# Two-layer attention and expert kernel: head transposes in two halves, one clamp per attention, another order of the pieces

## The chip, the cores and the metric

The kernel runs on one Trainium2 chip as one program on 8 cores, each of which computes 2 of the 16 sequences; the cores exchange nothing. The metric is the device time in microseconds of the slowest core. A core has five engines with in-order queues: TensorE (PE), VectorE (DVE), ScalarE (ACT), GpSimd (POOL) and SyncE (SP), which only issues transfers here. They wait for each other by semaphores.

## The reference

Two transformer layers on x of shape (16, 128, 128), each with self-attention, cross-attention to a context of 128 positions, and 8 experts of which the 2 best per position are used. All experts are computed for all positions. Layer 0 (post-norm, biases, ReLU experts, LayerNorm with gain and bias):

```
t2 = _mha(tgt, tgt, tgt, ...);      x = _layernorm(tgt + t2, n1_g, n1_b)
t2 = _mha(x, memory, memory, ...);  x = _layernorm(x + t2, n2_g, n2_b)
t2 = _moe(x, ...);                  x = _layernorm(x + t2, n3_g, n3_b)
```

Layer 1 (pre-norm, RMS norm, integer masks, SiLU experts plus one shared expert):

```
xn = rmsnorm(x, norm1_w);  h = x + mha(xn, xn, xn, tgt_mask, ...)
hn = rmsnorm(h, norm2_w);  h = h + mha(hn, encoder_output, encoder_output, src_mask, ...)
hn = rmsnorm(h, norm3_w);  return h + moe_ffn(hn, ...)
scores = where(mask == 0, -65504, q k^T / sqrt(8));  attn = softmax(scores)     # 16 heads of 8
```

## The kernel before

A core has two batches, b = 0 and 1, and goes through four attentions ("stages" st: layer 0 self and cross, layer 1 self and cross) and two expert blocks (l = 0, 1). The work is cut into named pieces, and one long string `ORDER` lists them as `name.b.st.index` or `name.b.l.expert`. Each engine walks through the whole string and issues the pieces that are its own, so the string sets the order on every engine at once; across engines only the semaphores in the pieces count. TensorE, VectorE, ScalarE and GpSimd take their pieces so:

- TensorE: `kproj`, `qproj` projections of keys, values and queries; `s1` first scores (four groups, used for the row maxima only); `nt` transpose of the row shifts; `s2` second scores, key-major, with the shift inside (four); `mz` sum of the values over blocked keys (stages 2 and 3); `av` attention times values (four); `tk` transposes of the heads to position-major; `hb` transpose of the normalised heads; `op` output projection; `fm` transpose of the normalised rows; `lg` router logits; `h`, `y` first and second product of an expert; `gt`, `b2` the gates' bias term; `w0` to `w3` matmuls on zeros whose result nobody reads, placed in waits (the code calls them `keep_clock`).
- VectorE: `ab` key remainder; `ka` some of the keys scaled by head; `va` values copy; `qa` queries split by head (two scalings); `mx` row maxima (four); `nm` the negated row shift; `sd` one shift row into QB; `ot0` copy of the first two head groups; `cw` weighted blocked sum; `nr` division by the softmax sum (AN, in layer 1 after the sum OW); `rs` residual and the norm's sums; `yn` normalised rows; `ad` expert sum; `hs` SiLU product; `rank`, `gates`; `masks`; `j1`, `j2` the norm between the layers.
- ScalarE: `kh`, `qh`, `qf` copies of the projections; `sc` the other shift row, and at stages 2 and 3 the exponential of CA; `ex` the four exponentials; `ot1` copy of the last two head groups; `at`, `ns` copies after `hb` and `fm`; `hr` expert activation.
- GpSimd: `kc` keys by head; `ql` query remainder; `kb` copy of the keys; `pw` the power -0.5 of a norm; `af` gain and bias; `x0`.

Each batch has four PSUM banks of its own: SC0, SC1, OB, TB. TB takes the queries, the shift rows, the heads' transposes and half of the expert results. The weights are issued by SyncE at the start, in one sequence.

What the change touches: `token_major` (line 499) waits for `ot0` and `ot1` (and at stages 2 and 3 for `cw`) and then issues four transposes. In the layer with masks, `shift` (line 807) follows every `nm` with an instruction that writes CA = min(NM - 65504, 8) for its half of the heads, and ScalarE's `shift_copy` reads both halves after the second.

Of the kernel before, what the change touches and what calls it, by code (L numbers as in the profile page):

```python
# [97 lines left out]
s1.1.0.3 sd.1.0.0 hb.0.0 sc.1.0.0 kproj.0.1 at.0.0 kh.0.1 mx.1.0.3 nm.1.0.1 op.0.0 s2.1.0.0
ex.1.0.0 rs.0.0 w3.0.0 nt.1.0.1 s2.1.0.1 sd.1.0.1 pw.0.0 yn.0.0 va.0.1 sc.1.0.1 av.1.0.0 ex.1.0.1
s2.1.0.2 fm.0.0 ns.0.0 s2.1.0.3 av.1.0.1 ex.1.0.2 qproj.0.1 ab.0.1 ot0.1.0 ex.1.0.3 qh.0.1  # L100
av.1.0.2 av.1.0.3 ot1.1.0 kc.0.1 w1.0.1 qa.0.1 tk.1.0 kb.0.1 qf.0.1 s1.0.1.0 nr.1.0 mx.0.1.0
s1.0.1.1 mx.0.1.1 s1.0.1.2 hb.1.0 w3.1.0 at.1.0 ql.0.1 op.1.0 mx.0.1.2 nm.0.1.0 kproj.1.1
nt.0.1.0 rs.1.0 s1.0.1.3 sd.0.1.0 sc.0.1.0 pw.1.0 w2.0.1 s2.0.1.0 kh.1.1 ex.0.1.0 mx.0.1.3 yn.1.0
nm.0.1.1 af.0.0 s2.0.1.1 fm.1.0 ns.1.0 ab.1.1 nt.0.1.1 w1.1.1 sc.0.1.1 qproj.1.1 sd.0.1.1
ex.0.1.1 s2.0.1.2 s2.0.1.3 av.0.1.0 va.1.1 qh.1.1 ex.0.1.2 av.0.1.1 kc.1.1 qa.1.1 ex.0.1.3
s1.1.1.0 av.0.1.2 av.0.1.3 ot1.0.1 mx.1.1.0 ot0.0.1 s1.1.1.1 s1.1.1.2 tk.0.1 mx.1.1.1 qf.1.1
kb.1.1 s1.1.1.3 nm.1.1.0 nr.0.1 nt.1.1.0 w2.1.1 hb.0.1 at.0.1 mx.1.1.2 ql.1.1 sd.1.1.0 af.1.0
w3.0.1 op.0.1 mx.1.1.3 nm.1.1.1 rs.0.1 sc.1.1.0 s2.1.1.0 ex.1.1.0 pw.0.1 nt.1.1.1 s2.1.1.1
sc.1.1.1 av.1.1.0 sd.1.1.1 ex.1.1.1 yn.0.1 s2.1.1.2 fm.0.1 av.1.1.1 s2.1.1.3 ns.0.1 ex.1.1.2
ex.1.1.3 lg.0.0 h.0.0.0 rank.0.0 av.1.1.2 hr.0.0.0 ot0.1.1 le.0.0 af.0.1 av.1.1.3 ot1.1.1 h.0.0.1  # L110
ib.0 gates.0.0 y.0.0.0 gt.0.0 hr.0.0.1 tk.1.1 ad.0.0.0 nr.1.1 gc.0.0 h.0.0.2 b2.0.0 h.0.0.3
xb.0.0 hr.0.0.2 hb.1.1 y.0.0.1 at.1.1 op.1.1 h.0.0.4 hr.0.0.3 ad.0.0.1 y.0.0.2 rs.1.1 pw.1.1
h.0.0.5 yn.1.1 y.0.0.3 fm.1.1 hr.0.0.4 hr.0.0.5 ad.0.0.2 h.0.0.6 ns.1.1 ad.0.0.3 y.0.0.4 lg.1.0
masks.0 hr.0.0.6 y.0.0.5 h.0.0.7 hr.0.0.7 ad.0.0.4 y.0.0.6 ad.0.0.5 h.1.0.0 rank.1.0 ad.0.0.6
le.1.0 gates.1.0 hr.1.0.0 y.0.0.7 ad.0.0.7 af.1.1 j1.0.0 gt.1.0 h.1.0.1 gc.1.0 y.1.0.0 b2.1.0
# [6 lines left out]
s2.0.2.2 s2.0.2.3 mz.0.2 ex.0.2.2 av.0.2.1 ex.0.2.3 pw.1.2 j2.1.0 av.0.2.2 pw.1.3 av.0.2.3 cw.0.2
yn.1.2 ot1.0.2 fm.1.2 ot0.0.2 ns.1.2 tk.0.2 nr.0.2 kproj.1.2 qproj.1.2 kproj.0.3 kh.1.2 va.1.2
qf.1.2 hb.0.2 qh.1.2 ab.1.2 ka.1.2 at.0.2 op.0.2 qa.1.2 va.0.3 rs.0.2 kc.1.2 ql.1.2 kh.0.3
s1.1.2.0 s1.1.2.1 s1.1.2.2 mx.1.2.0 pw.0.4 mx.1.2.1 yn.0.3 nm.1.2.0 fm.0.3 s1.1.2.3 mx.1.2.2
kb.1.2 nt.1.2.0 ns.0.3 ab.0.3 sc.1.2.0 qproj.0.3 sd.1.2.0 mx.1.2.3 s2.1.2.0 qh.0.3 qa.0.3
nm.1.2.1 s2.1.2.1 ex.1.2.0 kc.0.3 nt.1.2.1 sd.1.2.1 sc.1.2.1 s1.0.3.0 mx.0.3.0 qf.0.3 s1.0.3.1
s2.1.2.2 mx.0.3.1 mz.1.2 s1.0.3.2 ex.1.2.1 ex.1.2.2 s2.1.2.3 nm.0.3.0 ex.1.2.3 nt.0.3.0 s1.0.3.3
sd.0.3.0 cw.1.2 ql.0.3 av.1.2.0 av.1.2.1 av.1.2.2 mx.0.3.2 av.1.2.3 kb.0.3 ot0.1.2 sc.0.3.0
s2.0.3.0 mx.0.3.3 nm.0.3.1 ot1.1.2 tk.1.2 ex.0.3.0 kproj.1.3 nr.1.2 nt.0.3.1 kh.1.3 sd.0.3.1  # L130
s2.0.3.1 sc.0.3.1 ab.1.3 hb.1.2 at.1.2 s2.0.3.2 ex.0.3.1 op.1.2 s2.0.3.3 mz.0.3 rs.1.2 av.0.3.0
av.0.3.1 pw.1.4 ex.0.3.2 av.0.3.2 ex.0.3.3 cw.0.3 yn.1.3 av.0.3.3 ot0.0.3 ot1.0.3 fm.1.3 tk.0.3
ns.1.3 nr.0.3 qproj.1.3 hb.0.3 va.1.3 qf.1.3 qh.1.3 at.0.3 qa.1.3 op.0.3 rs.0.3 kc.1.3 w1.1.3
# [1074 lines left out]
```

## Time and profile before

| | us |
|---|---|
| median of 3 runs | 155.4 (154.94 to 156.11) |
| the profiled execution | 154.76 |
| its span, slowest core | 152.9 |
| spans of the 8 cores | 151.6 to 152.9 |
| busy in the span: PE, DVE, ACT, POOL | 140.4, 103.6, 76.2, 48.7 |
| granted TensorE clock, all cores | 1.000 |

The profile is of one execution on the slowest core, number 7. Its time beside its span is what lies before the first and after the last instruction. A busy TensorE there is one that has an instruction under way, also where this is only a matmul on zeros or the tail of one. The attentions of layer 0 lie at about 5 to 45 us, the experts of layer 0 at 44 to 79, the attentions of layer 1 at 74 to 121 and the experts of layer 1 from 113 to the end; the batches are staggered, so neighbours overlap.

### The profile page before, as it was taken

The page shows a single profiled execution, that of the slowest core. Times are in us where ns is not written, and L with a number is a line of the kernel's source. Part 1 is how long each engine was busy: PE and PEld are TensorE (multiplying, and loading weights), DVE is VectorE, ACT ScalarE, POOL GpSimd, SP SyncE. Part 2 cuts the span into 40 slices and gives each one's busy share as a digit, 9 for nine tenths or more (in the row PEclk, how much of TensorE's full clock was granted, in tenths as well). Part 3 has the DMA queues.
Part 4 walks back from the last instruction along what each step waited for, and adds up shares of the span by engine and source line. Part 5 has one row for each costly group of instructions (what it writes and reads, how often), then busy time and mean ns, then how long its engine had stood idle before and what let it go on. Part 6 is the DMA issues. An engine that isn't in the chain of part 4 may idle for free.

```text
span 152.9 us, 3414 instructions; the slowest of 8 cores (151.6 to 152.9 us)
## 1 busy us (share of the span) xinstructions
PE 140.4 (92%) x1218; PEld 116.6 (76%) x1218; DVE 103.6 (68%) x320; ACT 76.2 (50%) x209; POOL 48.7 (32%) x94
## 2 busy tenths in 40 slices
PE   7879899988999999999999849999699999999993
PEld 1546575574579999999986626797379899999993
DVE  0499785967944358555687698775797477647572
ACT  3554467275377566665537605665237433421420
POOL 4487617482730020112702385606330001000000
PEclk9999999999999999999999999999999999999999
DMA  4999999999940000000000000000000000000001
GB/s 124 156 297 284 244 354 234 314 345 319 330 175 2 0 0 4 0 0 0 0 6 0 0 2 4 0 0 4 0 0 0 4 2 0 4 0 0 0 4 34
DMA packets 7088, 12.42 MB, mean 81 GB/s; under 512 B 920, under 2 KB 2080, under 8 KB 7072
## 3 DMA queue, kind: packets, MB, share of 16 engines
q1 hardware_dynamic: 6784, 12.13, 27.3%
q8 instruction: 10, 0.16, 0.4%
q10 hardware_dynamic: 288, 0.08, 0.2%
q14 instruction: 6, 0.05, 0.1%
HBM read 12.07 MB, written 0.13 MB: 80 GB/s over the span
## 4 chain that ended last, share of the span: by engine, by line
PE 69%; DVE 15%; issue 7%; DMA 3%; POOL 2%; ACT 2%; ACTq 0%; POOLq 0%
PE SC L539 20%; PE TB L559 11%; PE OB L559 10%; DVE MX L805 5%; PE SC L481 4%; PE SC L483 3%; DMA CV<-consts 3%; PE SC L426 3%; PE OB L494 3%; PE TB L506 2%; PE SC L349 2%; PE SC L494 2%; DVE QA L799 2%; PE SC L478 1%; PE TB L450 1%
## 5 line engine op out<-in xcount | busy, mean ns | idle before, releaser
L1106 POOL TENSOR_TENSOR RD<-RE,EXPN 128x1 f32<-128x1 f32 x12 | 6.6, 552 | 55.8 <-DVE RE L876 28.6
L721 ACT ACTIVATE HT<-SC,CV 128x128 f32<-128x128 f32 x64 | 18.3, 369 | 11.6 <-PE SC L539 6.0
L685 ACT ACTIVATE PT<-SC 128x512 f32<-128x512 f32 x32 | 18.7, 597 | 9.6 <-PE SC L483 9.3
L481 PE MATMUL SC<-QA,A 128*128 128x256 f32 x64 | 20.8, 349 | 0.4 <-DVE QB L829 0.3
L726 ACT ACTIVATE HT<-SC 128x512 f32<-128x512 f32 x18 | 10.5, 597 | 17.5 <-PE SC L539 13.6
L990 DVE SCALAR_TENSOR_TENSOR HT<-HT,SC 128x512 f32<-128x512 f32 x18 | 12.2, 686 | 9.3 <-ACT HT L726 9.2
L539 PE MATMUL SC<-XT,W1b 128*128 128x128 f32 x144 | 18.3, 275 | 0.0
L805 DVE TENSOR_REDUCE MX<-SC 128x4 f32<-128x512 f32 x24 | 16.1, 687 | 2.3 <-PE SC L426 1.8
L539 PE MATMUL SC<-XT,W1a 128*128 128x128 f32 x128 | 17.3, 278 | 0.0
L539 PEld LDWEIGHTS SC<-XT,W1b 128*128 128x128 f32 x144 | 17.2, 192 | 0.0
L483 PE MATMUL SC<-QB,KB 128*128 128x256 f32 x64 | 16.5, 281 | 0.0
L539 PEld LDWEIGHTS SC<-XT,W1a 128*128 128x128 f32 x128 | 15.6, 192 | 0.6 <-issue 0.2
L1067 POOL TENSOR_SCALAR A<-AB,CV 128x256 fp32r<-128x256 f32 x24 | 11.7, 506 | 11.8 <-DVE AB L772 5.9
L481 PEld LDWEIGHTS SC<-QA,A 128*128 128x128 f32 x64 | 12.2, 191 | 2.3 <-issue 1.7
L426 PE MATMUL SC<-A,QA 128*128 128x512 f32 x24 | 11.9, 531 | 1.8 <-issue 1.2
L483 PEld LDWEIGHTS SC<-QB,KB 128*128 128x128 f32 x64 | 12.1, 189 | 0.4
L559 PE MATMUL TB<-W2b,HT 128*128 128x128 f32 x80 | 10.2, 275 | 0.0
L559 PEld LDWEIGHTS TB<-W2b,HT 128*128 128x128 f32 x80 | 9.6, 192 | 0.0
L799 DVE TENSOR_SCALAR QA<-QH,CV 128x256 fp32r<-128x256 f32 x16 | 7.8, 527 | 2.2 <-ACT QH L665 2.2
L1007 DVE SCALAR_TENSOR_TENSOR X<-OB,G,X 128x128 f32<-128x128 f32 x16 | 5.5, 348 | 5.5 <-PE OB L559 5.0
L1088 POOL TENSOR_SCALAR KB<-A 64x1024 fp32r<-64x1024 f32 x8 | 8.6, 1069 | 1.7 <-DVE A L784 1.3
L559 PE MATMUL OB<-W2a,HT 128*128 128x128 f32 x64 | 8.5, 276 | 0.0
(149 smaller groups left out, 284.6 us busy)
## 6 DMA issues: line engine op xcount, KB each, us to landing
W1b<-w SPq DMA_DIRECT2D x9, 256.0 KB, 7.2
W2b<-w SPq DMA_DIRECT2D x9, 256.0 KB, 9.6
W1a<-w SPq DMA_DIRECT2D x8, 256.0 KB, 7.2
W2a<-w SPq DMA_DIRECT2D x8, 256.0 KB, 8.1
WA<-att_w SPq DMA_DIRECT2D x3, 384.0 KB, 10.3
RV<-rows SPq DMA_DIRECT2D x1, 548.0 KB, 7.4
MI<-masks SPq DMA_DIRECT2D x1, 512.0 KB, 9.7
WA<-att_w SPq DMA_DIRECT2D x2, 192.0 KB, 3.5
```

The source lines that it names most:

```text
L426: pe.matmul(o[:], QA[b][:, a, j, :], A[b][:, a], start=st < 2, stop=True, skip_group_check=True).then_inc(s1[b], 1)
L481: pe.matmul(half, A[b][:, a, 2 * c2 + cc, :], QA[b][:, a], start=st < 2, stop=False, skip_group_check=True)
L483: i = pe.matmul(half, KB[b][:, a, 2 * c2 + cc, :], QB[b][:, a], start=False, stop=True, skip_group_check=True)
L539: i = pe.matmul(SC[x % 2][b][:, c * S:(c + 1) * S], W1[l][:, e, c * 128:(c + 1) * 128], XT[(1, 4)[l]][b][:], start=True, stop=True)
L559: i = pe.matmul(y_bank(b, x), HT[x % 2][b][:, c, :], W2[l][:, e, c, :], start=c == 0, stop=c == HC - 1, skip_group_check=True)
L685: act.activation(PT[b][:, u, :], s2_bank(b, u)[:], ACT.Exp).then_inc(ex[b], 1)
L721: i = act.activation(HT[x % 2][b][:, c, :], SC[x % 2][b][:, c * S:(c + 1) * S], ACT.Relu, bias=B1[:, e, c:c + 1])
L726: act.activation(HT[x % 2][b][:].rearrange("p c t -> p (c t)"), SC[x % 2][b][:], ACT.Tanh, scale=0.5).then_inc(th[b], 1)
L799: i = dve.tensor_scalar(QA[b][:, :, j, :], QH[b][:], col(QM + j), None, ALU.mult)
L805: dve.tensor_reduce(MX[b][:, a, j, :], s1_bank(b, g)[:].rearrange("p (c k) -> p c k", c=CS), AX.X, ALU.max).then_inc(mx[b], 1)
L990: dve.scalar_tensor_tensor(HT[x % 2][b][:].rearrange("p c t -> p (c t)"), HT[x % 2][b][:].rearrange("p c t -> p (c t)"), 1.0, SC[x % 2][b] ...
L1067: i = pool.tensor_scalar(A[b][:, :, c, :], AB[b][:], col(CM + c), 1.0, ALU.mult, ALU.mult)
```

## The change

Three things. The piece `tk` becomes `tk0` and `tk1`, each with two of the four transposes and with the wait for its own copy of the heads. The clamp into CA is no longer done after each of an attention's two shifts but once after the second, over both halves. The string `ORDER` has another order of the same pieces, with `tk0` and `tk1` in place of `tk`; no piece is added or left out otherwise.

```diff
 ORDER = """
-kproj.0.0 qproj.0.0 kh.0.0 va.0.0 ab.0.0 kc.0.0 qh.0.0 qa.0.0 qf.0.0 kproj.1.0 w0.0.0 ka.0.0
+kproj.0.0 qproj.0.0 kh.0.0 kproj.1.0 va.0.0 qh.0.0 qf.0.0 ab.0.0 kc.0.0 kh.1.0 w0.0.0 ql.0.0
...
-            def token_major(b, st):
-                pe.wait_ge(ot0[b], st + 1)
-                pe.wait_ge(ot1[b], st + 1)
-                if st >= 2:
-
-                    pe.wait_ge(cw[b], st - 1)
-                for u in range(4):
+            def token_major(b, st, half):
+                if half == 0:
+                    pe.wait_ge(ot0[b], st + 1)
+                    if st >= 2:
+
+                        pe.wait_ge(cw[b], st - 1)
+                else:
+                    pe.wait_ge(ot1[b], st + 1)
+                for u in (2 * half, 2 * half + 1):
                     i = pe.transpose(TB[b][:, u * S:(u + 1) * S], OT[b][:, u, :], ID)
                 i.then_inc(tk[b], 1)
...
-                elif name == "tk":
-                    token_major(b, *of)
+                elif name == "tk0":
+                    token_major(b, *of, 0)
+                elif name == "tk1":
+                    token_major(b, *of, 1)
...
-                    act.wait_ge(ca[b], 2 * (st - 1))
+                    act.wait_ge(ca[b], st - 1)
...
-                    dve.wait_ge(nm[b], 2 * st + a + 1)
-                    dve.tensor_scalar(CA[b][:, 8 * a:8 * a + 8].rearrange("p (c j) -> p j c", c=CS),
-                                      dst.bitcast(F32), NEG, 8.0, ALU.add, ALU.min)\
-                        .then_inc(ca[b], 1)
+                    if a == 1:
+                        dve.wait_ge(nm[b], 2 * st + 2)
+                        both = NM[b][:, :, HALF:].rearrange("p a (j c) -> p a j c", j=JS)[:, :, :, 0:CS]
+                        dve.tensor_scalar(CA[b][:].rearrange("p (a c j) -> p a j c", a=2, c=CS),
+                                          both.bitcast(F32), NEG, 8.0, ALU.add, ALU.min)\
+                            .then_inc(ca[b], 1)
...
-                dve.wait_ge(tk[b], st + 1)
+                dve.wait_ge(tk[b], 2 * st + 2)
```

The instructions in order at three places. The number behind a tile is the batch, one before it the bank or buffer: SC0_1 is bank SC0 of batch 1. Line numbers of the changed kernel are some 3 to 7 higher.

VectorE at stage 3 of batch 0, from the blocked sum (CW) to the next maxima, before:

```order
L842 TENSOR_TENSOR CW_0<-TB_0,CE_0 128x144
L922 TENSOR_SCALAR YN_1<-X_1,RD_1 128x128
L835 COPY OT_0<-OB_0 128x256
L851 TENSOR_TENSOR OW_0<-TB_0,CW_0 128x144
L855 RECIPROCAL RS_0<-OW_0 128x16
L859 TENSOR_TENSOR AN_0<-OW_0,RS_0 128x128
L794 COPY VA1_1<-SC1_1 128x16x8
L799 TENSOR_SCALAR QA_1<-QH_1,CV 128x2x128 x2
```

and in the change:

```order
L929 TENSOR_SCALAR YN_1<-X_1,RD_1 128x128
L842 COPY OT_0<-OB_0 128x256
L799 COPY VA1_1<-SC1_1 128x16x8
L777 TENSOR_TENSOR AB_1<-SC0_1,KHM_1 128x256
L858 TENSOR_TENSOR OW_0<-TB_0,CW_0 128x144
L862 RECIPROCAL RS_0<-OW_0 128x16
L866 TENSOR_TENSOR AN_0<-OW_0,RS_0 128x128
L804 TENSOR_SCALAR QA_1<-QH_1,CV 128x2x128 x2
```

The values copy VA and the key remainder AB of batch 1 now stand ahead of the division of batch 0; AB stood before `rs.1.2` in the kernel before.

VectorE at stage 2 of batch 1, from the residual's sums of batch 0 on, before:

```order
L868 TENSOR_SCALAR RE_0<-SS_0 128x1
L805 TENSOR_REDUCE MX_1<-SC0_1 128x4
L805 TENSOR_REDUCE MX_1<-SC1_1 128x4
L922 TENSOR_SCALAR YN_0<-X_0,RD_0 128x128
L817 TENSOR_SCALAR NM_1<-MX_1,MF 128x2x4
L822 TENSOR_SCALAR CA_1<-NM_1 128x2x4
L805 TENSOR_REDUCE MX_1<-OB_1 128x4
L772 TENSOR_TENSOR AB_0<-SC0_0,KHM_0 128x256
L829 CAST QB_1<-TB_1 32x128
```

and in the change:

```order
L875 TENSOR_SCALAR RE_0<-SS_0 128x1
L777 TENSOR_TENSOR AB_0<-SC0_0,KHM_0 128x256
L810 TENSOR_REDUCE MX_1<-SC0_1 128x4
L929 TENSOR_SCALAR YN_0<-X_0,RD_0 128x128
L810 TENSOR_REDUCE MX_1<-SC1_1 128x4
L822 TENSOR_SCALAR NM_1<-MX_1,MF 128x2x4
L810 TENSOR_REDUCE MX_1<-OB_1 128x4
L836 CAST QB_1<-TB_1 32x128
```

The normalised rows YN of batch 0 stand behind one maximum, not two, the key remainder AB ahead of both, and the first clamp CA is gone.

TensorE at stage 1 of batch 0, from the first group of its second scores on, before:

```order
L481 MATMUL SC0_0<-QA_0,A_0 128x256
L483 MATMUL SC0_0<-QB_0,KB_0 128x256
L520 MATMUL OB_1<-CV,YN_1 128x128
L450 MATMUL TB_0<-CV,NM_0 128x128
L349 MATMUL SC0_1<-WARM 128x512 x3
L402 MATMUL TB_1<-XT0_1,WA1 128x128 x2
```

and in the change:

```order
L523 MATMUL OB_1<-CV,YN_1 128x128
L451 MATMUL TB_0<-CV,NM_0 128x128
L482 MATMUL SC0_0<-QA_0,A_0 128x256
L484 MATMUL SC0_0<-QB_0,KB_0 128x256
L482 MATMUL SC0_0<-QA_0,A_0 128x256
L484 MATMUL SC0_0<-QB_0,KB_0 128x256
L495 MATMUL OB_0<-PT_0,VA1_0 9x128 x4
L403 MATMUL TB_1<-XT0_1,WA1 128x128 x2
```

The transpose of batch 1's normalised rows (YN_1) stood behind the second group of second scores (SC0_0); now it stands ahead of it. The three matmuls on zeros have moved further back.

## Rows read from the trace of the kernel before

**Rows 1.** Page: busy time by engine, and the chain that ended last by engine.
```profile
PE 140.4 (92%) x1218; PEld 116.6 (76%) x1218; DVE 103.6 (68%) x320; ACT 76.2 (50%) x209; POOL 48.7 (32%) x94
...
PE 69%; DVE 15%; issue 7%; DMA 3%; POOL 2%; ACT 2%; ACTq 0%; POOLq 0%
```

**Rows 2.** Windows: stretch, length, then busy us and count by engine, clock, transfers.
```profile
core 7: us, PE busy (x) PEld busy (x) DVE busy (x) ACT busy (x) POOL busy (x), PEclk, DMA share, GB/s
...
60.00:70.00 10.00, 10.00 (x89) 9.74 (x88) 5.22 (x22) 6.43 (x25) 1.09 (x2) 1.00 0.01 2
...
80.00:90.00 10.00, 8.31 (x82) 6.13 (x80) 7.80 (x28) 5.30 (x13) 4.27 (x8) 1.00 0.00 1
90.00:100.00 10.00, 8.80 (x77) 6.10 (x77) 8.66 (x23) 4.71 (x12) 5.91 (x10) 1.00 0.01 2
100.00:110.00 10.00, 8.44 (x84) 6.74 (x83) 6.96 (x25) 5.21 (x14) 3.42 (x6) 1.00 0.01 2
```

**Rows 3.** Timeline of VectorE, 74 to 125: start, us, engine, line, operation, [idle before].
```profile
77.06 0.30 DVE L829 CAST QB<-TB 32x128 fp32r<-32x128 f32 x1
...
87.42 1.29 DVE L799 TENSOR_SCALAR QA<-QH,CV 128x256 fp32r<-128x256 f32 x2
...
90.76 0.59 DVE L922 TENSOR_SCALAR YN<-X,RD 128x128 f32<-128x128 f32 x1
91.27 0.22 DVE L817 TENSOR_SCALAR NM<-MX,MF 128x8 fp32r<-128x8 f32 x1
91.52 0.17 DVE L822 TENSOR_SCALAR CA<-NM 128x8 f32<-128x8 f32 x1
91.60 0.68 DVE L805 TENSOR_REDUCE MX<-OB 128x4 f32<-128x512 f32 x1
...
107.28 0.69 DVE L859 TENSOR_TENSOR AN<-OW,RS 128x128 f32<-128x128 f32 x1
...
108.09 0.60 DVE L799 TENSOR_SCALAR QA<-QH,CV 128x256 fp32r<-128x256 f32 x2
```

**Rows 4.** Timeline of VectorE, 5 to 50.
```profile
14.90 0.61 DVE L784 TENSOR_SCALAR A<-AB,CV 128x256 fp32r<-128x256 f32 x2
...
20.55 0.17 DVE L813 TENSOR_SCALAR NM<-MX 128x8 fp32r<-128x8 f32 x1
20.63 0.29 DVE L893 TENSOR_TENSOR RR<-OB,X 128x128 f32<-128x128 f32 x1
...
21.78 0.30 DVE L829 CAST QB<-TB 32x128 fp32r<-32x128 f32 x1
```

**Rows 5.** The heads' transposes (line 506): what ended the idle time before them.
```profile
  DVE OT L835: 1.7, 5
  issue: 0.6, 2
```

**Rows 6.** Timeline of TensorE, 78 to 120.
```profile
91.41 0.33 PE L520 MATMUL OB<-CV,YN 128*128 128x128 f32 x1 [0.96 <-DVE YN L922]
...
93.09 0.38 PE L478 MATMUL SC<-MA,IDB 128*128 128x512 bf16 x1
...
105.98 0.63 PE L506 MATMUL TB<-CV,OT 128*128 128x128 f32 x4 [0.18 <-DVE OT L835]
...
108.02 0.33 PE L511 MATMUL OB<-CV,AN 128*128 128x128 f32 x1 [0.96 <-DVE AN L859]
```

**Rows 7.** Timeline of TensorE, 0 to 50.
```profile
15.56 0.49 PE L426 MATMUL SC<-A,QA 128*128 128x512 f32 x1
...
21.47 0.27 PE L450 MATMUL TB<-CV,NM 128*128 128x128 f32 x1
...
31.48 0.39 PE L481 MATMUL SC<-QA,A 128*128 128x256 f32 x1
...
36.12 0.47 PE L426 MATMUL SC<-A,QA 128*128 128x512 f32 x1 [0.74 <-issue]
```

**Rows 8.** Timeline of GpSimd, 74 to 125.
```profile
104.86 1.84 POOL L1067 TENSOR_SCALAR A<-AB,CV 128x256 fp32r<-128x256 f32 x4
```

**Rows 9.** Timeline of ScalarE, 5 to 50.
```profile
33.90 0.63 ACT L665 ACTIVATE QH<-TB,CB 128x128 fp32r<-128x128 f32 x2
```

More of the change, by code:

```diff
@@ L98 @@
[L98 to L115, printed above, removed]
@@ L122 @@
[L122 to L133, printed above, removed]
@@ new lines @@
+nt.0.1.0 s1.0.1.2 s1.0.1.3 sd.0.1.0 mx.0.1.2 sc.0.1.0 mx.0.1.3 w2.0.1 ql.0.1 s2.0.1.0 pw.1.0
+yn.1.0 kh.1.1 fm.1.0 ex.0.1.0 nm.0.1.1 nt.0.1.1 ns.1.0 ab.1.1 va.1.1 s2.0.1.1 av.0.1.0 sd.0.1.1
+sc.0.1.1 qproj.1.1 kc.1.1 s2.0.1.2 ex.0.1.1 s2.0.1.3 qh.1.1 ex.0.1.2 ex.0.1.3 w1.1.1 qa.1.1
+s1.1.1.0 av.0.1.1 av.0.1.2 mx.1.1.0 av.0.1.3 af.0.0 s1.1.1.1 ot0.0.1 ot1.0.1 tk0.0.1 tk1.0.1
+s1.1.1.2 mx.1.1.1 qf.1.1 nm.1.1.0 nt.1.1.0 kb.1.1 nr.0.1 mx.1.1.2 sd.1.1.0 w2.1.1 sc.1.1.0
+s1.1.1.3 hb.0.1 ql.1.1 af.1.0 at.0.1 w3.0.1 op.0.1 mx.1.1.3 s2.1.1.0 nm.1.1.1 ex.1.1.0 rs.0.1
@@ new lines @@
+pw.0.1 nt.1.1.1 s2.1.1.1 av.1.1.0 sc.1.1.1 sd.1.1.1 yn.0.1 s2.1.1.2 fm.0.1 ex.1.1.1 ns.0.1
+ex.1.1.2 s2.1.1.3 av.1.1.1 ex.1.1.3 ib.0 h.0.0.0 hr.0.0.0 lg.0.0 av.1.1.2 rank.0.0 av.1.1.3
+ot1.1.1 ot0.1.1 le.0.0 h.0.0.1 h.0.0.2 hr.0.0.1 y.0.0.0 gates.0.0 gt.0.0 tk0.1.1 tk1.1.1 gc.0.0
+hr.0.0.2 b2.0.0 af.0.1 h.0.0.3 ad.0.0.0 xb.0.0 y.0.0.1 nr.1.1 hb.1.1 ad.0.0.1 y.0.0.2 at.1.1
+op.1.1 rs.1.1 h.0.0.4 hr.0.0.3 ad.0.0.2 pw.1.1 hr.0.0.4 y.0.0.3 h.0.0.5 yn.1.1 ad.0.0.3 hr.0.0.5
+y.0.0.4 fm.1.1 h.0.0.6 ns.1.1 ad.0.0.4 h.1.0.0 y.0.0.5 af.1.1 masks.0 hr.0.0.6 lg.1.0 h.0.0.7
@@ new lines @@
+y.1.0.6 sd.0.2.0 y.1.0.7 sc.0.2.0 nm.0.2.1 ad.1.0.6 nt.0.2.1 s2.0.2.0 sc.0.2.1 ad.1.0.7 s2.0.2.1
+ex.0.2.0 ex.0.2.1 av.0.2.0 j1.1.0 pw.1.2 sd.0.2.1 s2.0.2.2 j2.1.0 s2.0.2.3 ex.0.2.2 av.0.2.1
+mz.0.2 ex.0.2.3 av.0.2.2 av.0.2.3 pw.1.3 ot1.0.2 ot0.0.2 yn.1.2 fm.1.2 cw.0.2 tk0.0.2 tk1.0.2
+nr.0.2 ns.1.2 kproj.1.2 qproj.1.2 va.1.2 kh.1.2 ab.1.2 hb.0.2 ka.1.2 at.0.2 kproj.0.3 op.0.2
+qh.1.2 kh.0.3 kc.1.2 qa.1.2 kb.1.2 s1.1.2.0 va.0.3 rs.0.2 pw.0.4 ab.0.3 s1.1.2.1 s1.1.2.2
+mx.1.2.0 qf.1.2 yn.0.3 mx.1.2.1 fm.0.3 s1.1.2.3 ns.0.3 nm.1.2.0 nt.1.2.0 sc.1.2.0 qproj.0.3
@@ new lines @@
+mx.1.2.2 qh.0.3 ql.1.2 sd.1.2.0 s2.1.2.0 mx.1.2.3 qa.0.3 nm.1.2.1 kc.0.3 s2.1.2.1 nt.1.2.1 qf.0.3
+s1.0.3.0 ex.1.2.0 sd.1.2.1 mx.0.3.0 s1.0.3.1 sc.1.2.1 mx.0.3.1 nm.0.3.0 s2.1.2.2 s1.0.3.2
+s1.0.3.3 ex.1.2.1 nt.0.3.0 s2.1.2.3 mx.0.3.2 mz.1.2 ex.1.2.2 ql.0.3 ex.1.2.3 mx.0.3.3 av.1.2.0
+av.1.2.1 av.1.2.2 sd.0.3.0 sc.0.3.0 kb.0.3 nm.0.3.1 cw.1.2 ot0.1.2 av.1.2.3 nt.0.3.1 s2.0.3.0
+ot1.1.2 sc.0.3.1 tk0.1.2 tk1.1.2 sd.0.3.1 ex.0.3.0 s2.0.3.1 nr.1.2 ex.0.3.1 kproj.1.3 hb.1.2
+s2.0.3.2 at.1.2 op.1.2 ex.0.3.2 s2.0.3.3 rs.1.2 kh.1.3 mz.0.3 ex.0.3.3 av.0.3.0 cw.0.3 pw.1.4
```

55 lines of the change are left out of this document (31 added, 24 removed).

## The prediction

> **What bounds the kernel now.** I read the page first: TensorE is busy 140.4 of 152.9 us and holds 69% of the chain that ended last, VectorE 15% [rows 1]. Then the windows by stage. In the experts (60 to 70 us) TensorE is busy for all of the 10 us; in the attention stages of the second layer it is busy for 8.31, 8.80 and 8.44 of each 10 us, beside a VectorE at 7.80, 8.66 and 6.96 [rows 2]. So there are two regimes. Where the experts run, TensorE's work is the bound and a new order of the same work brings nothing; but whatever time the attention before them gains or loses is carried on. In attention, two batches take turns in four in-order queues, and what counts is the wait that ends last at each hand-over. Only there can this change act.
>
> The change removes no matrix work. It moves no transfer: SyncE's queue is the same. All times below are starts in the profile of before.
>
> **The merged clamp (CA).** Eight small instructions become four. With one behind it, the row shift NM at 91.27 lets the next row maximum start at 91.60, 0.33 us later [rows 3]; without one, NM at 20.55 lets its successor start at 20.63, 0.08 us later [rows 4]. So a clamp costs VectorE 0.25 us, four of them 1.0 us in all. The merged one is twice as wide; I price it like the old one (0.17 us busy at 91.52 [rows 3]), since these are 8 or 16 values a lane. Of the four removed, only the one at 91.52 stands with VectorE's queue full behind it and TensorE waiting: 0.25 us. The other three lie before waits of VectorE for TensorE or beside experts; I count them zero, and 0.75 us if that cover were gone. The exponential on ScalarE that reads CA waited for both clamps before, so its wait is not new.
>
> **The split head transposes.** Eight pieces of four transposes become sixteen of two. The first half no longer waits for ScalarE's copy of the heads (ot1), the second no longer for VectorE's (ot0). But of the idle time before these transposes, 1.7 us in five cases ended with VectorE's copy, which the first half still needs, and 0.6 us in two with something else [rows 5]. In every place of the new order the second half follows the first directly among matrix instructions, so the split can hide at most two transposes. The four transposes of a piece start 0.11 us apart (the piece at 105.98 takes 0.63 us, of which a single transpose as at 108.02 takes 0.33, and three starts the other 0.30 [rows 6]): 0.2 us a piece at best, nothing where ot0 is last. The bounds over all eight are 0 and 1.6 us. I count it once, 0.2 us, at stage 3 of batch 0: there VectorE's copy comes forward in the new order, so that ScalarE's becomes the later one.
>
> **The new order, first layer's attention (5 to 45 us).** The scaling of batch 1's keys ran at 14.90 behind the queries' and ended at 15.51 [rows 4], and its first scores followed at 15.56 [rows 7]. Now the keys' scaling stands ahead of a copy for which TensorE isn't waiting yet; the scores can go half a microsecond earlier. Most of this is given back. The three matmuls on zeros that stood before the transpose at 21.47 [rows 7] now stand ahead of batch 0's output projection: the transpose gains some 0.5, but the projection comes 0.2 later, behind it the residual on VectorE, and behind that the copy QB at 21.78 [rows 4] for which batch 1's third scores wait. In the next hand-over two maxima and the second scores (31.48 [rows 7]) go behind batch 1's normalised rows, and two value products behind the scores at 36.12 [rows 7]. I take **-0.2 us** for the stretch; the ends are -0.5 (all of the first gain kept) and +0.8 (the second scores' delay passed on, below).
>
> **The hand-over out of layer 0 (71 to 85 us).** The copy QB at 77.06 stood in a gap of VectorE [rows 3]. It now goes behind both row maxima, so 0.3 us of copy stand ahead of the shift, the last two expert sums of batch 1 and its LayerNorm, from which batch 1's next attention starts. Against it stands the small clamp that is gone. **+0.2 us**, with ends 0 and +0.5 (the copy and its wait).
>
> **Second layer, batch 1 stage 2 (88 to 100 us).** TensorE sat idle 0.96 us before batch 0's transposed rows at 91.41 [rows 6], waiting for YN at 90.76 [rows 3], which stood behind two maxima. Now it stands behind one maximum and the key split AB: 0.4 us earlier for the transpose. With the clamp's 0.25 the second scores of batch 1 (93.09 [rows 6]) start 0.3 us earlier. A third is lost to the queue behind them, since the key copies on GpSimd that ended late in the old chain are now early but their user stands behind batch 1's value products. **-0.2 us**; ends 0 and -0.6.
>
> **Stage 3, batch 0 (100 to 109 us).** The transposes at 105.98 waited for VectorE's copy OT [rows 6], and that stood behind the normalised rows of batch 1. Those come 0.2 to 0.3 us earlier with what was gained above; the split takes another 0.2. The transpose of the heads at 108.02, before which TensorE idled 0.96 us [rows 6], and with it the output projection, the last scores and the entry to the last experts come **0.45 us** earlier; ends 0 and 0.96. Against it, VA and AB of batch 1 now stand between OT and the division, one copy and one subtraction; they fit in the wait for the transposes. The GpSimd steps that follow AB, four scalings of keys in 1.84 us at 104.86 [rows 8], start a microsecond later, and so run beside the division and the scaling of queries.
>
> **A rule against this.** The trace shows what such company costs: the two scalings QA took 1.29 us at 87.42 beside a busy GpSimd, 0.60 us at 108.09 beside an idle one, and the division AN took 0.69 us at 107.28 [rows 3]. The Trainium skill, page "SBUF — State Buffer", section "Who interferes with whom", says that VectorE and GpSimd share one pair of ports and that it is an exclusive lock: the loser of the two blocks until the other's instruction is over. By that rule the queries' scaling after the division would again take 1.29. That is a rival below; in my sum it is hidden, since the last scores wait for the output projection and three matmuls on zeros, some 0.7 us after the division.
>
> **The sum** is -0.2 + 0.2 - 0.2 - 0.45 = -0.65 us; the ends of the four terms add up to -2.1 and +1.3. The profiled execution took 154.76 us (span 152.9 and 1.9 around it) and would become 154.1. The median of the runs shown, 155.4, lies 0.64 above the profiled one; so I forecast a median of **154.7 us**, 0.4% less. What a measurement can tell from no change is about 1%, 1.55 us: the three runs of before alone span 1.2 us.
>
> **Rivals.**
> - *The waits go whole.* If both 0.96 us idles of TensorE (91.41 and 108.02 [rows 6]) vanish, they give 1.9 us where I count 0.65, and the median is 153.5. For it: VectorE is the busiest partner there, both waits are for it, and each hides one order's choice. Against it: VectorE is itself 8.66 of 10 us busy around the first [rows 2], so its next piece is late in turn. Chance 0.25.
> - *GpSimd gives it back.* In stage 3 the key scalings fall on the division and on QA; if QA's 0.69 us more (1.29 for 0.60 [rows 3]) is on the path, the sum is zero and the median 155.4. The page's lock works this way. Chance 0.12.
> - *In-order waits in the first layer.* TensorE now waits for batch 1's normalised rows ahead of batch 0's second scores (31.48 [rows 7]). With two maxima ahead of those rows the scores start 0.8 us late; the exponential behind them holds ScalarE's copy of the queries (33.90 [rows 9]), that holds QA, and that the scores at 36.12, behind which the value products (0.33 us each, two of them newly) now queue: 0.8 + 0.7 = 1.5 us, less my 0.65: median 156.3. It decides from the point where the queries' copy starts after 34.5; I put it at 33.75, as the rows it copies come no later than before. Chance 0.15.
> - The split does nothing anywhere because ot0 is always last: 154.9, inside the forecast.
>
> **Chances.** Forecast 0.48, and the three rivals 0.25, 0.12 and 0.15. Faster by over 1% (under 153.85): most of the first rival and a little of the forecast, 0.25. Slower by over 1%: half of the third and a little more, 0.10. Within 1%: 0.65. The range must reach to both outer cases: 152.8 (the first rival with the spread of a median) to 156.5.
>
> **What would show it.** Right: the experts of layer 0 start 0.2 us earlier; batch 1's stage-2 projections start at the old 85; the transpose at 91.41 appears near 91.0 and the one at 108.02 near 107.4, with idle times before them of 0.5 us; everything behind the last attention is shifted as one block by 0.65; four rows of CA. Wrong: a wait of TensorE for YN near 31.5 over 1 us that still stands at 36.12; QA near 107 at 1.29 us followed by idle TensorE; new idle time inside the expert stretches, where I count none: there the order has changed too, and a product that waits for its activation would show as idle before the W2 matmuls. The forecast fails most easily by the many small moves between 5 and 45 us that I have summed up in one term.

## The result, and the profile after

The changed kernel took **154.58 us** (median of 13 runs, 154.09 to 155.8), the kernel before 155.5 on the same chip (13 runs). The ratio is **0.9954, interval 0.9933 to 0.9976**. The forecast was 154.7, a little faster. On a second chip it was 155.12 us, ratio 0.9977 [0.9957, 0.9998]. So the kernel is faster by 0.2 to 0.5%; on the second chip the interval ends just short of 1. The number of the forecast was met, but its terms were not, as the trace shows: it was met by luck.

The page of the changed kernel (core 2; the profiled execution took 154.82 us, its span 152.6): busy time by engine, then the chain that ended last.

```profile
PE 141.9 (93%) x1218; PEld 118.0 (77%) x1218; DVE 102.5 (67%) x316; ACT 75.8 (50%) x209; POOL 48.4 (32%) x94
...
PE 79%; DVE 14%; DMA 2%; issue 2%; ACT 1%
```

Against [rows 1] four VectorE instructions are gone and TensorE holds more of the chain. By windows (length, busy us and count of each engine, granted clock):

```profile
80.00:90.00 10.00, 8.88 (x84) 6.46 (x82) 7.94 (x29) 5.06 (x13) 3.46 (x6) 1.00 0.00 1
90.00:100.00 10.00, 8.23 (x74) 5.69 (x72) 9.38 (x23) 4.44 (x11) 6.65 (x12) 1.00 0.01 2
100.00:110.00 10.00, 9.20 (x91) 7.32 (x87) 6.27 (x24) 5.43 (x14) 2.58 (x6) 1.00 0.01 2
```

TensorE is busier than in [rows 2] around 85 and 105 (8.88 for 8.31, 9.20 for 8.44), and less busy around 95 (8.23 for 8.80), where VectorE went from 8.66 to 9.38. The places that the forecast named, in TensorE's timeline (start, duration, what it is, idle time before and what ended it):

```profile
36.27 0.47 PE L427 MATMUL SC<-A,QA 128*128 128x512 f32 x1 [0.19 <-issue]
...
91.27 0.33 PE L523 MATMUL OB<-CV,YN 128*128 128x128 f32 x1 [0.97 <-DVE YN L929]
...
93.44 0.38 PE L479 MATMUL SC<-MA,IDB 128*128 128x512 bf16 x1 [0.26 <-DVE QB L836]
...
107.75 0.33 PE L514 MATMUL OB<-CV,AN 128*128 128x128 f32 x1 [0.43 <-DVE AN L866]
```

Batch 0's transposed rows still wait 0.97 us, and batch 1's second scores at stage 2 are later than in [rows 6] (93.44 for 93.09). The wait before the last heads' transpose is 0.43 for 0.96 us. In the first stretch, VectorE and GpSimd:

```profile
14.44 1.38 DVE L804 TENSOR_SCALAR QA<-QH,CV 128x256 fp32r<-128x256 f32 x2
...
14.17 1.05 POOL L1095 TENSOR_SCALAR KB<-A 64x1024 fp32r<-64x1024 f32 x1 [2.06 <-DVE A L789]
```

Batch 1's queries are scaled in 1.38 us, for the copy of the keys (KB) now runs beside them. In the kernel before the same pair took

```profile
14.12 0.86 DVE L799 TENSOR_SCALAR QA<-QH,CV 128x256 fp32r<-128x256 f32 x2
```

At stage 2 it went the other way: 1.29 us in [rows 3], and now, with KB starting only 0.2 us before it ends,

```profile
87.75 0.82 DVE L804 TENSOR_SCALAR QA<-QH,CV 128x256 fp32r<-128x256 f32 x2
...
88.33 1.14 POOL L1095 TENSOR_SCALAR KB<-A 64x1024 fp32r<-64x1024 f32 x1 [0.16 <-POOL A L1074]
```

**A ruler for all runs.** Counted from ScalarE's first copy of keys (`kh.0.0`, 5 to 6 us into the span), the pieces of one kernel come at the same distances in every profiled execution, unless inputs come late or the granted clock falls: behind batch 0's first scores of stage 1 within 0.05 us, before them within some 0.2. So each kernel can be cut in three: up to batch 0's first scores of stage 1 (`s1.0.1.0`), on to layer 0's experts (`h.0.0.0`), and the rest. The table has these lengths, worked out from the starts on the cores with neither disturbance. Beside them stand, over all cores of the compared runs, how many showed a mean granted clock under 0.9955 ("at half clock", explained below), and how many of the others had a span over 153 us. The medians are each of the chip that ran the kernel, and a ratio is to the kernel before on that chip. One execution each of the changed kernel on its second chip, of "KB waits for QA" and of "before, more zeros" took some 172 us in a slower state of the chip; these three are in the medians alone.

```
kernel                     first  second  rest    sum    half clock  over 153  median  ratio
before, chip 9             20.7   17.2    108.7   146.6  45 of 224   40        155.73
changed, two chips         21.5   16.6    108.3   146.4   7 of 200    4        154.58  0.9954
order alone                21.8   16.6    109.9   148.2  13 of 48    35        158.38  1.0133
split and clamp alone      20.7   17.2    108.5   146.4  19 of 88     6        155.32  0.9979
old first layer            20.7   17.2    108.2   146.1   6 of 96    14        155.45  0.9970
changed, no split          21.7   16.6    108.9   147.2  23 of 96    23        156.42  1.0067
changed, clamp per shift   21.5   16.6    109.3   147.3  20 of 96    37        156.28  1.0063
old first, late x0         20.8   16.6    108.3   145.7   3 of 48     0        154.29  0.9929
before, late x0            20.6   17.2    108.7   146.5  20 of 96     3        155.05  0.9971
KB waits for QA            19.9   17.0    108.6   145.5  14 of 72     0        154.59  0.9938
before, more zeros         20.7   17.2    108.7   146.6   0 of 88     7        155.17  0.9971
combined                   19.9   16.6    108.3   144.8   0 of 48     0        152.70  0.9825
```

### The profile page after: what moved, and what is told of

Same layout as the page of the kernel before. It is cut to its first block, busy times and chain, and to the rows that moved or that the text cites. A ratio compares the mean times of both kernels' runs of the same rounds, so it can differ in the third digit from the quotient of the medians.

```text
span 152.6 us, 3406 instructions; the slowest of 8 cores (151.4 to 152.6 us)
## 1 busy us (share of the span) xinstructions
PE 141.1 (92%) x1218; PEld 116.9 (77%) x1218; DVE 102.6 (67%) x316; ACT 75.7 (50%) x209; POOL 48.5 (32%) x94
## 4 chain that ended last, share of the span: by engine, by line
PE 76%; DVE 16%; DMA 3%; issue 2%; ACT 2%; ACTq 0%
PE SC L542 21%; PE TB L562 11%; PE OB L562 9%; DVE MX L810 6%; PE SC L482 4%; PE SC L484 4%; PE OB L495 3%; PE SC L427 3%; DMA CV<-consts 3%; PE SC L495 3%; DVE QA L804 2%; PE TB L509 2%; PE SC L479 2%; PE SC L350 2%; PE OB L523 1%
## 5 line engine op out<-in xcount | busy, mean ns | idle before, releaser
L1014 DVE SCALAR_TENSOR_TENSOR X<-TB,G,X 128x128 f32<-128x128 f32 x16 | 5.6, 350 | 7.3 <-PE TB L562 7.1
L804 DVE TENSOR_SCALAR QA<-QH,CV 128x256 fp32r<-128x256 f32 x16 | 8.3, 556 | 2.6 <-ACT QH L670 2.4
L681 ACT ACTIVATE QB<-TB 32x128 fp32r<-32x128 f32 x16 | 4.3, 268 | 11.0 <-PE TB L451 10.8
```

Source lines behind the costliest of these rows:

```text
L804: i = dve.tensor_scalar(QA[b][:, :, j, :], QH[b][:], col(QM + j), None, ALU.mult)
```

## The experiments

### Which part carries it: order, parts, first layer

*The kernel before, unchanged.* 

> The kernel before once more, unchanged, to have its spans core by core in many executions. The two profiled executions differ by 0.3 us in span (152.9 and 152.6), and from the first keys' copy on ScalarE to the end by less than 0.1 us on average over the cores (146.7 and 146.6), while the medians differ by 0.9. Theory 1 (the gain is inside the program and the one execution profiled was a quick one): the slowest span of the kernel before is mostly near 153.3 and that of the change near 152.5. Theory 2 (the gain is in how the start bears late transfers): the mean over all cores' spans differs by less than 0.3 us and only the slowest core differs. Against its twin the ratio should be 1.000 within 0.3%.

Measured: 155.81 us, ratio 1.0008 [0.9992, 1.0024], so the comparison resolves 0.2%. Its sum against the changed kernel's, 146.6 to 146.4, says that only 0.2 us of the gain is in the program. The median's gain of 0.9 us is mostly elsewhere, and what differs are the two counts, of cores at half clock and of spans over 153; the runs below test each by itself.

*The order alone*: the new `ORDER`, with

```diff
-tk0.0.2 tk1.0.2
+tk.0.2
-                        dve.wait_ge(nm[b], 2 * st + 2)
+                    dve.wait_ge(nm[b], 2 * st + a + 1)
```

> The change's order with neither the split nor the merged clamp: four transposes in one piece at the place of the second half, a clamp after each shift. My prediction gives the split 0.2 us and the clamp 0.25 us, so this kernel should be 0.45 us slower than the change, 155.0 for 154.6. The rival (the port that VectorE and GpSimd share: what the order sets side by side decides) gives the two edits next to nothing: 154.6 to 154.7, and at batch 1's stage 2 the same times as in the change within 0.3 us.

Measured: 158.38 us, ratio 1.0133 [1.0091, 1.0175]. Both expectations fell. The order by itself is 1.3% slower than the kernel before, and needs the other two edits.

*The split and the merged clamp alone*, in the old order (`tk.b.st` becomes `tk0.b.st tk1.b.st` in its place). 

> The order of before, with the split halves side by side at the old place and the merged clamp. By my prediction at most the 0.25 us of the clamp and nothing of the split (VectorE's copy is the later one there): 155.3 for 155.5. By the rival nothing, 155.5. If the edits carry the whole change, 154.6.

Measured: 155.32 us, 0.9979 [0.9959, 0.9999]; 0.2 us less in the program. So the same two edits bring 0.2 us in the old order and 1.8 us (148.2 to 146.4) in the new.

*The old first layer*: the old order up to `h.0.0.0`, the changed one behind it. 

> The change, but with the order of before up to the first expert of layer 0, and the change's order behind it. The prediction has the first stretch of the change 0.2 us ahead of before, so this kernel would be 0.2 us slower than the change: 154.8. The two traces show the opposite: in the change batch 1's first scores come 0.7 us later relative to the first keys' copy, and the first expert 0.3 us later. By that this kernel is 0.3 us faster than the change, 154.3, and its first scores of batch 1 come 9.4 us behind the first keys' copy, not 10.1.

Measured: 155.45 us, 0.997 [0.9948, 0.9991]. In the program it is 0.3 us shorter than the changed kernel (146.1), yet its median is not better: 14 of its spans are over 153. This first pointed at a gain of the new first stretch that the sums don't hold.

### What the split and the merged clamp are worth in the new order

The changed kernel again, on the chip of the next three runs. 

> The changed kernel unchanged, on the chip of the three kernels beside it, as their common base. On its first chip it took 154.6 us, 0.9954 of the kernel before. Expected: a ratio of 0.993 to 0.998 here. Theory A (the gain is in the program: shorter waits on every core): first copy of the keys to the end 146.4 us on the undisturbed cores, as on the first chip, against 146.6 for the kernel before. Theory B (most of the median's gain is in two tails, the cores that start late and the cores whose TensorE is granted 1.2 GHz for 3.4 us near 108 us): the same difference of 0.2 us in the program, but at most 1 core in 30 with a mean granted clock under 0.99, where the kernel before has about 1 in 6.

Measured: 155.12 us, 0.9977 [0.9957, 0.9998], 5 of 96 cores at half clock, 146.35 us in the program: theory B, with 0.2 us left for theory A.

*No split*:

```diff
-tk0.0.3 ns.1.3 tk1.0.3
+ns.1.3 tk.0.3
+                pe.wait_ge(ot0[b], st + 1)
+                pe.wait_ge(ot1[b], st + 1)
+                for u in range(4):
```

> The changed kernel with the four head transposes in one piece again, at the place of the second half; its order and the merged clamp stay. By the prediction (the split is worth 0.2 us once, at stage 3 of batch 0): 0.2 us slower than the changed kernel. By the traces of the kernel that had the new order alone: the transposes start 0.3 us later behind the same copy of the heads in three places (stage 0 and stage 2 of batch 0, stage 3 of batch 0), with 0.28, 0.16 and 0.45 us between the two kernels there, in sum 0.9 us: about 155.5 us where the changed kernel has 154.6.

Measured: 156.42 us, 1.0067 [1.0044, 1.009], 0.9% over the changed kernel; 0.9 us in the program, at the three places named (0.28, 0.17, 0.44), and 23 of 96 cores at half clock for 5 of 96. TensorE at stage 3 of batch 0 without the split (core 2), and then with it (core 0):

```profile
105.67 0.33 PE L519 MATMUL OB<-CV,YN 128*128 128x128 f32 x1
106.28 0.63 PE L505 MATMUL TB<-CV,OT 128*128 128x128 f32 x4 [0.29 <-DVE OT L836]
...
108.14 0.33 PE L510 MATMUL OB<-CV,AN 128*128 128x128 f32 x1 [0.79 <-DVE AN L860]
```

```profile
105.10 0.33 PE L523 MATMUL OB<-CV,YN 128*128 128x128 f32 x1
105.44 0.68 PE L509 MATMUL TB<-CV,OT 128*128 128x128 f32 x4
...
107.13 0.33 PE L514 MATMUL OB<-CV,AN 128*128 128x128 f32 x1 [0.43 <-DVE AN L866]
```

From the transpose of the rows (YN) to that of the normalised heads (AN) it is 2.47 us without and 2.03 with the split: 0.27 by the transposes' own start, the rest in the division behind them.

*A clamp per shift*:

```diff
-                    if a == 1:
-                        dve.wait_ge(nm[b], 2 * st + 2)
+                    dve.wait_ge(nm[b], 2 * st + a + 1)
```

> The changed kernel with a clamp after each of an attention's two shifts again; its order and the split transposes stay. By the prediction (0.25 us at the one clamp at stage 2 of batch 1): 0.25 us slower than the changed kernel. By the traces of the kernel that had the new order alone: 0.45 us at stage 2 of batch 1, where the clamp stands behind the shift and ahead of the third maximum, and 0.5 us at stage 3 of batch 1, where TensorE waits for the second scores; in sum 0.9 to 1.2 us, about 155.6 us.

Measured: 156.28 us, 1.0063 [1.0035, 1.0091]; 0.34 us at stage 2 of batch 1 and 0.62 at stage 3, in sum 1.0. VectorE and GpSimd (core 3):

```profile
91.64 0.42 DVE L827 TENSOR_SCALAR CA<-NM 128x8 f32<-128x8 f32 x1
...
111.78 0.98 DVE L827 TENSOR_SCALAR CA<-NM 128x8 f32<-128x8 f32 x1
...
114.56 0.18 DVE L827 TENSOR_SCALAR CA<-NM 128x8 f32<-128x8 f32 x1
...
111.69 1.04 POOL L1093 TENSOR_SCALAR KB<-A 64x1024 fp32r<-64x1024 f32 x1
```

A clamp of eight values a lane takes 0.98 us when a copy of keys began just before it, 0.18 when GpSimd is idle. The new order puts KB there.

### The first stretch and the late inputs

*Old first, late x0*: the old order up to `s1.0.1.0`, the changed one behind, and on GpSimd

```diff
-kc.1.0 x0.0 kb.1.0 ql.1.0
+kc.1.0 ql.1.0 kb.1.0 x0.0
```

> The order of the kernel before up to the first scores of stage 1 (batch 0), the changed order from there on, the split and the merged clamp everywhere; and GpSimd takes x0, which reads the inputs that land last, behind batch 1's query remainder and key copies, not ahead of them. Theory of the segments (the change loses 0.75 us up to those scores, and gains 0.58 behind them up to the experts): 146.1 - 0.6 = 145.5 us from the first copy of keys to the end on undisturbed cores. Rival (the loss and the gain are one exchange of work across the cut): 146.1, as when the whole first layer has the old order. Theory of the late inputs (x0 holds batch 1's keys on the cores whose inputs land late): spans of undisturbed cores no longer reach 153.9; their upper tenth is within 0.6 us of the mean. If both hold: a median of 153.6 to 154.0 us; if only the first, 154.6; if none, 155.3.

Measured: 154.29 us, 0.9929 [0.9913, 0.9945]; the program takes 145.7 us, and no span is over 153. The median is 0.3 us above the range expected for both theories, the program's time 0.2. So the changed order's gain between the first scores of stage 1 and the experts (17.2 to 16.6) is its own, and so is its loss before them (20.7 to 21.5); they can be had apart.

*Before, late x0*: the kernel before with `x0.0` behind `ql.1.0`, nothing else. 

> The kernel before with one piece moved: GpSimd takes x0, which reads the rows and inputs that land last, behind batch 1's key copies and query remainder, not ahead of them. On the cores whose inputs land in time nothing changes, as the key copies start at the same time anyway (they wait for a scaling on VectorE). Theory of the late inputs: the long tail of undisturbed cores (17 to 40 of 224 spans over 153 us in the kernel before) is x0 waiting on GpSimd with batch 1's keys behind it; now none, or nearly none, is over 153, the highest falls from 154 to 153 and the median of the time by 0.4 to 0.7 us, to 0.996 of the kernel before. Rival (the late cores are late for the inputs of TensorE as well): the tail stays and the ratio is 1.000.

Measured: 155.05 us, 0.9971 [0.995, 0.9993]; 3 of 76 spans over 153 where the kernel before, on the same chip, has 16 of 158. The tail is thinner, not gone: the highest of these spans is 154.1, not 153, and a core of this kernel's own trace (core 6) is still 0.7 us late up to the first scores of stage 1, with x0 out of the way. So the rival holds for a part of it. How x0 holds up a core is in the trace of the kernel before. GpSimd on a core with late inputs (core 7), then on one in time (core 0):

```profile
13.90 0.46 POOL L1096 TENSOR_TENSOR BS<-RV 128x128 f32<-128x128 f32 x1 [2.13 <-DMA Xin<-x_tok]
...
15.65 1.03 POOL L1088 TENSOR_SCALAR KB<-A 64x1024 fp32r<-64x1024 f32 x1
```

```profile
12.02 0.46 POOL L1096 TENSOR_TENSOR BS<-RV 128x128 f32<-128x128 f32 x1 [0.25 <-DMA Xin<-x_tok]
...
14.31 1.04 POOL L1088 TENSOR_SCALAR KB<-A 64x1024 fp32r<-64x1024 f32 x1 [0.51 <-DVE A L784]
```

What reads x0's result first, the residual on VectorE, starts 4.6 us after x0's end even on the late core, but x0 stands ahead of the keys that batch 1 waits for. The changed order has KB ahead of x0 and is spared this.

### GpSimd beside VectorE

*KB waits for QA*, on top of the last but one:

```diff
+                pool.wait_ge(qa[b], st + 1)
                 pool.wait_ge(kc[b], st + 1)
-kc.1.0 ql.1.0 kb.1.0 x0.0
+kc.1.0 kb.1.0 ql.1.0 x0.0
-af.0.0 kb.1.1
+kb.1.1
```

with `af.0.0` behind `pw.1.0`. 

> The kernel with the old first stretch and the changed rest, with one wait added and two pieces moved: GpSimd's key copies wait for VectorE's scaling of the queries of the same attention, so that the two never run beside each other; x0 goes behind batch 1's key copies and query remainder; the first gain-and-bias step goes behind the power that follows it. Theory of the shared port: the scalings of the queries at stage 1 took 1.40 us (batch 0) and 0.99 (batch 1) beside GpSimd, and take 0.6 to 0.7 now; TensorE's first scores wait for them, so the first gives 0.5 to 0.75 and the second 0.2 to 0.35 us: 145.7 - 0.9 = 144.8 us from the first copy of keys to the end, a median of about 153.4, and 0.987 of the kernel before. Rival (the scalings are slow for another reason, or VectorE's next wait takes the gain): 145.6 us in the program, ratio 0.993.

Measured: 154.59 us, 0.9938 [0.9916, 0.996], 145.5 us in the program. Queries of stage 1, batch 0, without the wait (VectorE, GpSimd, TensorE of core 3):

```profile
24.81 1.40 DVE L803 TENSOR_SCALAR QA<-QH,CV 128x256 fp32r<-128x256 f32 x2 [0.85 <-ACT QH L669]
...
24.89 1.17 POOL L1094 TENSOR_SCALAR KB<-A 64x1024 fp32r<-64x1024 f32 x1
...
26.31 0.70 PE L426 MATMUL SC<-A,QA 128*128 128x512 f32 x2 [0.46 <-issue]
```

and with it:

```profile
24.62 0.61 DVE L803 TENSOR_SCALAR QA<-QH,CV 128x256 fp32r<-128x256 f32 x2 [0.85 <-ACT QH L669]
...
25.32 1.04 POOL L1095 TENSOR_SCALAR KB<-A 64x1024 fp32r<-64x1024 f32 x1 [0.73 <-DVE QA L803]
...
25.42 0.72 PE L426 MATMUL SC<-A,QA 128*128 128x512 f32 x2
```

The mechanism is as expected: 0.79 us off the scaling, and the scores 0.89 earlier, 0.19 of it from before. The size isn't: up to the second scaling of queries 0.9 us were gained, and 0.2 were left in the sum. The next collision took it: the query remainder QL, now earlier, fell on the row shift.

```profile
36.37 0.68 DVE L817 TENSOR_SCALAR NM<-MX 128x8 fp32r<-128x8 f32 x1
...
36.30 0.72 POOL L1081 TENSOR_TENSOR QL<-QF,QH 64x256 f32<-64x256 f32 x1 [1.33 <-ACT QF L669]
```

(0.17 us in [rows 4].) A second one, KB at stage 2 against the residual's sums, cost 0.30.

### The clock

*Before, more zeros*: in the kernel before

```diff
+            def zeros_wait(b, n):
+                keep_clock(SC[0][b], n)
-qproj.1.3 hb.0.3
+qproj.1.3 w5.0.3 hb.0.3
-qa.1.3 op.0.3
+qa.1.3 w6.0.3 op.0.3
```

with n of 4 and 1 matmuls on zeros. 

> The kernel before with five matmuls on zeros more, four in TensorE's wait for the division at stage 3 of batch 0 (102 to 108 us) and one in the wait for the copy behind it; their result is read by nobody. Theory of the clock (a core whose TensorE waits twice there is sometimes granted 1.2 GHz for 3.4 us, which costs it 1.3 us): of 96 cores at most 3 show a mean granted clock under 0.9955 where the kernel before shows 15 to 23, and the median falls by 0.2 to 0.5 us, though the zeros cost up to 0.2. Rival (the clock falls for a reason outside these waits): 15 to 20 of 96 still do, and the time is 0.1 to 0.3 us longer.

Measured: 155.17 us, 0.9971 [0.9945, 0.9997]; 0 of 88 cores at half clock, against 58 of 216 of the kernel before on that chip, and the zeros cost nothing in the program (146.6). So the falls hang on these waits. What the zeros prevent, in the kernel before: windows of core 3 in one execution, then of core 0 in the same (the third figure from the end is the granted clock):

```profile
106.00:108.00 2.00, 1.04 (x9) 0.74 (x6) 1.54 (x5) 0.66 (x2) 1.47 (x2) 1.00 0.00 0
108.00:110.00 2.00, 1.63 (x6) 0.94 (x6) 1.07 (x6) 0.28 (x1) 0.00 (x0) 0.61 0.00 0
110.00:112.00 2.00, 2.00 (x7) 0.76 (x6) 0.68 (x2) 0.00 (x0) 1.73 (x4) 0.53 0.00 0
```

```profile
106.00:108.00 2.00, 0.93 (x5) 0.61 (x6) 1.45 (x5) 0.71 (x3) 0.51 (x1) 1.00 0.00 0
108.00:110.00 2.00, 1.91 (x9) 0.75 (x7) 1.65 (x6) 0.00 (x0) 1.17 (x2) 1.00 0.00 0
110.00:112.00 2.00, 1.78 (x12) 1.35 (x13) 1.93 (x6) 0.64 (x2) 1.00 (x3) 1.00 0.00 0
```

TensorE was busy 1.04 of 2 us, and then core 3 was granted 1.2 GHz from 108.46 to 111.87, 3.41 us; core 0, with the same waits and work and 0.93 of 2 us busy, was not. Its matmuls on zeros took 1.49 us instead of 0.81. That costs 1.3 us: core 3 needs 25.1 us from batch 1's first scores of stage 2 to the experts of layer 1, the six cores that kept their clock 23.8. Core 5 fell too, at the same place, and needs 24.9.

*Combined*: the old first stretch, late x0, the wait of KB in layer 0 only, QL of stage 1 (batch 1) behind the shift, and four and three matmuls on zeros where the new order's falls begin:

```diff
+                if st < 2:
+                    pool.wait_ge(qa[b], st + 1)
+                if b == 1 and st == 1:
+                    pool.wait_ge(nm[b], 2 * st + 1)
-kb.1.2 s1.1.2.0
+kb.1.2 w5.0.2 s1.1.2.0
-mx.1.2.1 fm.0.3
+mx.1.2.1 w6.0.2 fm.0.3
```

> All that the runs so far point to, in one kernel: the old first stretch and the changed rest; GpSimd's key copies wait for the scaling of the queries in layer 0 alone; its query remainder at stage 1 of batch 1 waits for the row shift too; and TensorE does seven matmuls on zeros in its two waits at stage 2 (four ahead of batch 1's first scores, three ahead of the transpose of batch 0's rows). Theory of the shared port: the two delays that took back the gain when the key copies waited (0.68 us for the shift at stage 1 of batch 1, where 0.18 is normal; 1.41 for the residual's sums at stage 2 of batch 0, where 1.11 is) go away: 145.5 - 0.4 - 0.3 = 144.8 us from the first copy of keys to the end on undisturbed cores. Theory of the clock: in the new order the 3.4 us at 1.2 GHz begin some 87 us behind that copy, in or after those two waits; with the zeros at most 3 of 96 cores show it (5 to 14 of 72 to 96 without). Both: a median of 153.1 us, 0.985 of the kernel before. Rival: the next piece takes the gain again and the zeros delay batch 1's scores: 145.5 us, 0.992.

Measured: **152.70 us** (152.5 to 153.72), 0.9825 [0.9801, 0.9849]; 144.8 us in the program, as expected, no core of 48 at half clock and none over 153. It beats both kernels: 1.8% less than before, and some 2.4 us less than the changed kernel on the same chip (155.12). Its page:

```profile
span 151.0 us, 3422 instructions; the slowest of 8 cores (150.1 to 151.0 us)
...
PE 142.3 (94%) x1225; PEld 118.3 (78%) x1225; DVE 100.4 (66%) x316; ACT 75.7 (50%) x209; POOL 48.1 (32%) x94
```

## Why the prediction came out, term by term

The median was forecast at 154.7 and came at 154.58. The terms that made the sum of -0.65 were measured in the program at -0.2 (+0.15, -0.25, +0.5 and -0.6 for -0.2, +0.2, -0.2 and -0.45), and the rest of the gain came from two effects that the prediction doesn't contain. That the number fits is luck.

- **The merged clamp.** Priced at 0.25 us, on the path once. That a small instruction of VectorE stands in TensorE's way was right, but the price was read from the old order and for one place. In the new order an own clamp per shift costs 0.34 and 0.62 us at two places, as it meets GpSimd there. The merged one was rightly taken as cheap as a single one: four rows in all, 0.20 us each in the mean.
- **The split.** Forecast 0.2 us once, at stage 3 of batch 0. Measured 0.9 us at three places; the one named gives 0.44. Both this price and the clamp's are against the new order without the edit; against the kernel before, the two edits bring 0.2 us together. [rows 5] was read as if it held for the new order. There ScalarE's copy ends after VectorE's in all three, by 0.25, 0.96 and 0.24 us, so the second half has something to wait for while the first works. TensorE's idle time before these transposes is now, for the weight loads,

```profile
  DVE OT L842: 0.4, 2
  ACT OT L695: 0.2, 1
```

- **The first layer, -0.2.** Wrong in sign: +0.75 up to the first scores of stage 1, -0.6 after, about +0.15. The step that failed is "the scores can go half a microsecond earlier". The keys' scaling was indeed early (13.47), but the queries' one behind it met KB and took 1.38 us, and the scores came 0.7 later. The rule of the port had been weighed at stage 3 only, where it did no harm.
- **The hand-over out of layer 0, +0.2.** Also wrong in sign: -0.25. The queue of VectorE behind 77 did get later, by some 0.5 us (the last two expert sums at 79.53 for 79.06), but that was made up again by 85 to 91 us, where batch 0's rows are transposed; a part of that is QA at 87, 0.82 us for 1.29.
- **Stage 2 of batch 1, -0.2.** Wrong in sign: +0.5. The transpose came 0.14 us earlier and not 0.4 (91.27, idle 0.97), which is less than what the hand-over had brought, and the second scores are 0.35 later, not 0.3 earlier. The step that failed is "now it stands behind one maximum and AB: 0.4 us earlier". The residual's sums ahead of them took 1.11 us instead of 0.80, since KB, which in the kernel before ran at 90.23 beside the row maxima, now ran at 88.33 beside them; and the maximum that went behind YN, with AB ahead of both, put the shift 0.58 us later (91.85 for 91.27), where it took 0.49 us for 0.22. What QA gained at 87, these lost.
- **Stage 3 of batch 0, -0.45.** Right in sign and place: -0.6, and the idle time of 0.43 was forecast as 0.5. The transpose came at 107.75, not 107.4; it starts only 0.2 us earlier on the ruler, as the 0.5 us lost at stage 2 had first to be made up. A good part of it is one that the prediction had as a danger: the division took 0.30 us for 0.69, as it ran beside a KB of 1.04 us (106.79) before and now runs beside the four key scalings, each of half a microsecond.
- **The rivals.** "The waits go whole" did not happen (0.97 stands). "GpSimd gives it back" did not happen where it was placed: QA at 107.77 took 0.90 us, and the last scores didn't wait for it. It happened at 14.44. "In-order waits in the first layer" did not: the scores after 36 started at 36.27 with 0.19 us idle. The sign set for it, a queries' copy after 34.5, was met to the letter (34.51), but by the time lost up to stage 1: from the first scores of stage 1 to that copy it is 6.8 us for 6.9 before. "The split does nothing" is excluded by the run without it. New idle time inside the experts, the last sign, did not come either: from layer 1's first expert to the end of its matrix and vector work it is 38.2 us for 38.1.
- **What was left out.** On the second chip the slowest core's span, in the mean over executions, fell from 153.62 to 153.00 us, by 0.62. The mean of cores without a clock fall fell by 0.27 (152.34 to 152.07), which is about the program's 0.2; the other 0.35 goes with fewer cores at half clock (5 of 96 for 53 of 224) and fewer long spans among the rest (2 of 91 over 153 for 17 of 171). That each of these can bring it is shown in the kernel before: late x0 alone gave a ratio of 0.9971, and so did the zeros alone. Why the changed order has fewer clock falls stays open. The slowest of eight cores is a maximum, and what happens to one core in five sets it. The time around the span grew in these runs from 1.87 to 2.13 us; why stays open.

## What to carry to other kernels

When the time is that of the slowest of several cores, read the spans and the clock of every core over many executions before weighing tenths of a microsecond in one trace: here a transfer's late landing and a clock fall, each on a fraction of the cores, weighed more than the reordering of the change. Each instruction moved on GpSimd is to be held against VectorE's queue at its new time, at every place and not at one, since a long copy there stops even the smallest VectorE instruction. And two edits that bring little in the old order (0.2 us) can be what a new order stands on (1.8 us), so price them in the order that they will run in.
